# Second inverse of a delta-rule stage turned through four banks, with one earlier pick and a merged half-row exchange

**Trace summary.** How to read it: one execution, slowest core, us unless ns; L and a number is a source line. 1 busy time by engine, 2 the same in 40 slices (tenths; PEclk the granted TensorE clock), 3 DMA queues, 4 the chain that set the end, 5 groups by cost and what they waited for, 6 DMA issues and landing times.

```text
span 1345.0 us, 32167 instructions
## 1 busy us (share of the span) xinstructions
PE 1183.5 (88%) x13844; PEld 746.0 (55%) x13844; DVE 762.1 (57%) x1590; ACT 542.9 (40%) x945; POOL 333.9 (25%) x433
## 2 busy tenths in 40 slices
PE   7988999989889999999979566777767699999998
PEld 5654222322222225668454455555655699999997
DVE  4466999779879901332559984588546721121221
ACT  2214778667667773221665633322102211111111
POOL 3224100465730304001131501265201240001000
PEclk9989999989889999997859666555556799999999
DMA  9872211200300014100000000000005369988882
GB/s 334 225 181 93 83 33 34 53 27 24 72 22 22 29 34 175 61 0 1 0 3 0 2 3 3 4 4 4 5 4 180 116 239 397 342 292 295 295 302 76
DMA packets 71112, 136.91 MB, mean 102 GB/s; under 512 B 9337, under 2 KB 44988, under 8 KB 65084
## 3 DMA queue, kind: packets, MB, share of 16 engines
q1 hardware_dynamic: 67100, 122.50, 27.2%
q0 software_dynamic: 3872, 12.37, 2.5%
HBM read 108.53 MB, written 27.17 MB: 101 GB/s over the span
## 4 chain that ended last, share of the span: by engine, by line
PE 72%; DVE 11%; issue 6%; POOL 4%; ACT 4%; DMA 3%; SPq 0%; POOLq 0%; DVEq 0%; ACTq 0%
PE ps L1637 12%; PE ps L1276 7%; PE ps L1289 7%; PE ps L1650 6%; PE ps L1217 5%; PE ps L1339 4%; PE ps L1350 4%; PE ps L1385 3%; PE ps L1229 3%; PE ps L1489 2%; PE ps L1526 2%; PE ps L1559 2%; DVE arena L1692 2%; PE ps L1435 1%; PE ps L1612 1%
## 5 line engine op out<-in xcount | busy, mean ns | idle before, releaser
L1692 DVE TENSOR_REDUCE arena<-ps 128x1 f32<-128x512 f32 x512 | 327.0, 684 | 58.3 <-PE ps L1217 55.9
L957 ACT ACTIVATE arena<-ps 128x1024 f32<-128x1024 f32 x256 | 247.9, 1021 | 74.6 <-PE ps L1276 74.4
L1637 PEld LDWEIGHTS ps<-arena 128*128 128x128 f32 x1472 | 167.8, 192 | 3.0 <-issue 1.3
L1637 PE MATMUL ps<-arena 128*128 128x128 f32 x1472 | 168.2, 274 | 1.4 <-issue 0.9
L1289 PE MATMUL ps<-arena 128*32 128x512 f32 x1024 | 138.3, 612 | 0.6 <-ACT arena L957 0.6
L1276 PE MATMUL ps<-arena 98*128 98x512 bf16 (+1 forms) x512 | 136.8, 388 | 0.8 <-ACT arena L957 0.5
L1217 PE MATMUL ps<-arena 64*128 64x512 bf16 (+2 forms) x512 | 117.9, 394 | 8.9 <-DMA arena<-q_rest 5.1
L1144 ACT ACTIVATE arena<-ps 128x256 f32<-128x256 f32 x92 | 35.3, 383 | 204.7 <-PE ps L1637 204.7
L1217 PEld LDWEIGHTS ps<-arena 64*128 64x128 bf16 (+2 forms) x512 | 29.0, 93 | 159.8 <-DVE arena L1692 132.2
L2094 DVE TENSOR_TENSOR arena<-ps,arena 128x256 f32<-128x256 f32 x92 | 39.0, 424 | 137.7 <-ACT arena L1144 137.7
L699 POOL TENSOR_TENSOR rstd<-var_eps,minus_half 128x1 f32<-128x1 f32 x64 | 38.6, 604 | 247.1 <-DVE var_eps L1678 247.1
(11 more groups left out here) (248 smaller groups left out, 1681.0 us busy)
## 6 DMA issues: line engine op xcount, KB each, us to landing
arena<-in_ew SPq DMA_DIRECT2D x23, 2048.0 KB, 9.0
arena<-in_ew SPq DMA_DIRECT2D x23, 1024.0 KB, 11.4
arena<-in_x_t SPq DMA_DIRECT2D x4, 2048.0 KB, 13.9
xs_dram<-arena POOLq DMA_DIRECT2D x1, 5911.0 KB, 20.5
arena<-xs_dram SPq DMA_DIRECT2D x1, 4626.0 KB, 24.0
q_main<-arena SPq DMA_DIRECT2D x8, 512.0 KB, 6.2
arena<-q_main SPq DMA_DIRECT2D x8, 512.0 KB, 7.1
av_dram<-arena SPq DMA_DIRECT2D x16, 256.0 KB, 2.0
```

The source lines that it names most:

```text
L957: act.activation(prob[:, n % 2, 2 * g:2 * g + 2, :], ps[:, 2 * g:2 * g + 2, :], ACT.Exp, scale=DH ** -0.5).then_inc(exp_out, 1)
L1637: mm = pe.matmul(ps[:, m, (2 * half + i) * ET:(2 * half + i + 1) * ET], ew1[:, slot, c, col:col + P], xst[:, t % 2, c, :], start=(c == 0), ...
L1692: dve.tensor_reduce(mxq[:, m % 2, half, qt, c:c + 1], ps[:, bank, :], AX.X, ALU.max).then_inc(max_out, 1)
```

**Starting point.**

| what | value |
|---|---|
| median of 3 runs | 1346.25 us (1345.13 to 1347.05) |
| the profiled execution's own time | 1347.01 us |
| its span in the trace | 1345.0 us |
| PE busy | 1183.5 us, 88% |
| DVE busy | 762.1 us, 57% |
| ACT busy | 542.9 us, 40% |
| share of the chain that ended last: PE, DVE, issue | 72%, 11%, 6% |
| L1350, PE matmul, 128*128 128x256 f32, x256 | 55.9 us busy, mean 379 ns |

**Computes.**

```python
def step(state, inp):
    q_t, k_t, v_t, a_t, b_t = inp
    state = a_t[..., None, None] * state
    stored = jnp.einsum('bhij,bhj->bhi', state, k_t)
    delta = b_t[..., None] * (v_t - stored)
    state = state + jnp.einsum('bhi,bhj->bhij', delta, k_t)
    o_t = jnp.einsum('bhij,bhj->bhi', state, q_t)
    return (state, o_t)
_, outs = jax.lax.scan(step, state0, (qT, kT, vT, aT, bT))
```

**Patch.** The second inverse's four turns go to four PSUM banks (4 to 7) and not to two in alternation, and each waits for a count of finished row groups instead of all rows and the decayed keys; the wait for the decayed keys follows the turns. ScalarE copies three of the four turned parts and VectorE one; before, each copied two. The first `pick` of the second half (tile 8) goes from the middle of the first inverse's row 15 to a place in front of that row, `pick(9)` takes its old place, and `decayed_betas(1)` goes from behind `pick(12)` to a place in front of it. The four 32-row exchange matmuls of each output tile become one over 128 rows; `swap` is a 128 x 128 block permutation, so the sums are the same.

```diff
+        inv_ok = sem("inv_ok")
...
+        def inverse_bank(n):
+            return 4 + n % (2 if n < 4 else 4)
+
         def take_inverse(eng, n):
...
-                src = ps[:, 4 + n % 2, :].rearrange("p (i c) -> p c i", i=4)
+                src = ps[:, inverse_bank(n), :].rearrange("p (i c) -> p c i", i=4)
...
                         for n in range(4, 8) if t else ():
                             decay_rows_back(n, 4 + n % 2)
-                        for n in (4, 6) if t else range(4):
+                        if t:
+                            act.wait_ge(inv_ok, 4)
+                        for n in range(4, 7) if t else range(4):
                             take_inverse(act, n)
...
                 def turn_inverse(half):
-                    pe.wait_ge(gk_ok, half + 1)
+                    if half == 0:
+                        pe.wait_ge(gk_ok, 1)
                     for n in range(4 * half, 4 * half + 4):
-                        if n % 4 >= 2:
+                        if half:
+                            pe.wait_ge(inv_ok, n - 3)
+                        elif n >= 2:
                             pe.wait_ge(tt_out[n % 2], n // 2)
-                        turn_rows(t_u[:, half].rearrange("p i u j -> p (u j) i"), n, 4 + n % 2).then_inc(tt_mm, 1)
+                        turn_rows(t_u[:, half].rearrange("p i u j -> p (u j) i"), n, inverse_bank(n)).then_inc(tt_mm, 1)
                     for i in range(2):
                         pe.wait_ge(tt_out[i], 2 * half + 2)
+                    pe.wait_ge(gk_ok, half + 1)
...
-                    for b in range(B):
-                        r = slice(32 * b, 32 * b + 32)
-                        pe.matmul(ps[r, t % 4, 0:D], swap[r, r], comb_qs[r, t, :].rearrange("p (r e x) -> p e r x", r=4, e=2),
-                                  start=True, stop=False, skip_group_check=True)
+                    pe.matmul(ps[:, t % 4, 0:D], swap[:, :], comb_qs[:, t, :].rearrange("p (r e x) -> p e r x", r=4, e=2),
+                              start=True, stop=False, skip_group_check=True)
...
-                    inverse_row(0, i, after_products=(8,) if i == DH - 1 else ())
+                    inverse_row(0, i, after_products=(9,) if i == DH - 1 else ())
...
                     if i == 14:
                         inverse_lengths(3)
-                pick(9)
+                        pick(8)
                 pick(10)
                 dve.wait_ge(gd_ok, 1)
                 dve.wait_ge(c_mm, NT)
                 decayed_keys(0)
                 pick(11)
+                decayed_betas(1)
                 pick(12)
-                decayed_betas(1)
                 pick(13)
...
                         decayed_keys(1)
-                        for n in (5, 7):
-                            take_inverse(dve, n)
+                        take_inverse(dve, 7)
...
                             inverse_row(1, i)
+                            if i % 4 == 3:
+                                dve.engine_nop().then_inc(inv_ok, 1)
```

**Forecast.** The path was taken to run from VectorE's picks to the inverse's turns and copies, then TensorE in the output tiles, paced by instruction supply. 1.4 + 0.4 + 3.1 = 4.9 us off 1346.25 gave 1341.4 us, range 1337.0 to 1345.3.

**Outcome.** Change in run time: -0.38%.

The changed kernel takes 1342.05 us (median of 18 runs, 1336.39 to 1348.81), beside 1346.19 us for the kernel before in the same comparison (18 runs, 1342.04 to 1353.63). The ratio is 0.9962, 95% interval 0.9947 to 0.9978: 5.1 us faster by the ratio, 3.0 to 7.1 by the interval, 4.1 us by the medians.

A forecast was written before the change was run, and what follows sets the result against it.

The forecast's parts named there:

- the supply of TensorE's instructions in the output tiles: Output tiles: instruction supply, not execution, sets the pace; 6 of 136 matmuls fewer per tile give 3.1 us over 16 tiles.
- the prediction's aside: Output tiles: one exchange product over 128 rows is two instructions, some 0.44 us, where a tile spent about 0.84 us.
- the prediction's rival: Output tiles: if execution set the spacing, 16 x 0.4 = 6.4 us would come, more with fewer stands; no chance given.
- The picks: VectorE before the second inverse: the wait before tile 10 goes, tile 12's moves to tile 13; 1.4 us, all on the path.
- The turn: Second inverse's turns: no waits for banks, ScalarE's three serial copies end near 825.4 and not 825.75; 0.4 us.
- The way in which the time would have ended higher: Second inverse's turn: ScalarE's serial copies end later and stands of 1.5 us are added; about 1349.5 us, slower at 0.06.

**Why the prediction was nearly right, and which step was mis-sized.**

The forecast was 1341.4 us, 4.9 us less than before; measured were 1342.05 us and a ratio of 0.9962, 5.1 us less (3.0 to 7.1). The sum came out, but one of its three terms was too small.

**The main cause is the supply of TensorE's instructions in the output tiles.** The change takes 96 matmuls with their weight loads away from them, the largest part of the gain: 2.8 us by the fit of the times below. The prediction said that these tiles are paced by instructions and not by execution, so that the exchange's shorter time counts for nothing and only the 6 matmuls fewer of 136 count, 3.1 us. Two runs show the pacing. Streaming 384 columns in the merged exchange added 6.9 us of execution and 0.45 us to the stretch of the 16 tiles. Cutting the exchange of a tile into 16 products, where the kernel before has four, left TensorE's busy time at 45.2 us (44.8 before) and made the stretch 11.8 us longer, 31 ns per added matmul with its weight load; the whole kernel became slower than before, ratio 1.0068. The DMA records of the traces show the supply itself: instructions come in packets of 16 KiB, and each of the 112 times that TensorE stands in "issue" (waiting for nothing else that the profile shows) in the output tiles of the eight kernels ends 1.2 to 1.6 us after such a packet has landed. At 31 ns the 16 x 6 matmuls that the change saves are worth 3.0 us. The merged exchange alone, in the kernel before, gave a ratio of 0.9973 (0.9962 to 0.9985), 3.6 us by it (2.0 to 5.1). Two details of this step were off without harm. The exchange itself did not get shorter, as the prediction's aside assumed (0.44 us, taken from a stage with a granted clock of 1.00, where this one has 0.50): it takes 1.15 us a tile for 0.84. Had execution set the pace, the change would have lost 16 x 0.31 = 5.0 us here, and not gained 6.4 as the prediction's rival had it. And the 3.1 us rest on one spacing of the stands, 4.12 us; the mean of that trace, (1019.56 - 965.17) / 14 = 3.89 us, gives 2.9.

The size is less sure than the cause. With four products the stretch took 62.89, 60.71 and 60.46 us in three traces, with the merged one 60.41, 59.98 and 60.66: 1.0 us between the means, with a spread of 2.4 among like instructions, so the traces alone do not show the 3.0. And with four products put back into the changed kernel the ratio stayed at 0.9962 (0.9940 to 0.9984), which neither excludes 3 us nor shows them.

**The picks: right in mechanism and nearly in size.** The prediction took away one wait of VectorE, 1.4 us, and moved another from tile 12 to tile 13. Both are in the trace after: no wait before tiles 10 and 12, 1.40 us before tile 13. The way from row 14 to the second inverse's first row shrank from 34.18 to 32.51 us, and to 32.50 in a run with this part alone, so 1.7 us; over all eight traces it took 34.17 and 34.18 with the old picks and 32.50 to 32.52 with the new ones. That run's ratio, 0.9983 (0.9965 to 1.0002), fits but would not show it alone.

**The turn: the step that was mis-sized.** The prediction rightly said that the row counts release nothing early, and that only the waits for banks go; it ended the sum at the start of the next products, 0.4 us earlier. With a granted clock of 1.00 that part is exact: 4.80 us before, 4.39 after. But behind the first 126 or 127 of these products TensorE stands in issue, and that stand shrank too. From the first turn to its end the old turn took 8.78 and 8.49 us and the new one 6.87, 7.14 and 7.47 us with the turns at the higher clock (granted 1.00), and 9.82 and 9.81 against 8.62 us at the lower (0.50). The term is 1.2 to 1.5 us and not 0.4. The instruction packet that this stand waits for shows why: it lands 1.2 to 1.5 us before the stand's end in all eight traces, and with the new turn it starts earlier. Counted from the first turn, it starts after 5.84 and 5.86 us with the old one and 4.49, 4.51 and 5.15 with the new one at the higher clock, after 7.15 and 7.17 against 6.25 at the lower. With the old turn it starts 1.0 to 1.1 us after the first of the products, with the new one 0.1 to 1.0 us after it. That it is asked for ahead of the wait for the copies where it starts so early is argued from this, not shown.

So the terms are 1.7, 1.2 to 1.5 and about 3.0 us, some 6 us; with the 1.0 us that the traces have for the exchange they are some 4, and the measured 5.1 (3.0 to 7.1) fits either. The five ratios of the change, its parts alone and the kernels with a part put back, fitted as sums of three parts and weighted by their intervals (one over the half-width squared, as if independent, though they share runs of the kernel before), give 1.5 us for the picks, 1.7 for the turn and 2.8 for the exchange, with half-widths of 2.0, 2.6 and 1.3 us: the times alone tell only the exchange's part from nothing, and the other two parts rest on the traces.

**What the first pair of traces overstated.** The spans of the two traces, before and after, differ by 7.4 us. The products of the first half were 0.9 us shorter at a granted clock of 0.64 for 0.59, and the turned decays 1.0 us shorter at 1.00 (2.4 GHz) for 0.63 (0.83 is the mean of the decays with the turns behind them). The change leaves TensorE's work there as it was, and like kernels differ by as much: the four traces with the new picks and the new turn show 28.24 to 30.06 us and 3.15 to 4.44 us for the two stretches, the four with the old turn 29.36 to 31.07 and 4.17 to 4.44. So these 2 us need not come from the change. That they are chance is likely and not shown, since the shortest ones all have the new turn.

The way in which the time would have ended higher, ScalarE's three copies in series ending later and more stands behind them, did not come: they ended 818.37 + 3.58 - 817.61 = 4.3 us after the first turn began, the old ones 4.7 us after it.

**What to carry to other kernels.**

Where TensorE stands in issue at regular counts of instructions, price a change by the instructions that it removes or adds, and leave execution out as long as the stand is longer than what is added: here 31 ns per matmul and weight load, and nearly nothing for half as many columns again. Merge small products there even if the merged one runs longer. When a wait is shortened just ahead of such a stretch, follow the sum to the end of the next stand and not only to the start of the next product; and size a gain of 0.3% from several traces and a test that enlarges the cost, since like stretches differed by more than two microseconds between executions.

**What the runs showed of the hardware that was not expected.**

The stands come once in 128 matmuls with their 128 weight loads: between the stands that end at 976.42 and 980.54 in the trace before lie 27 + 2 + 2 + 6 + 91 = 128 matmuls. Their spacing hardly follows the work: 3.3 to 4.3 us with four products, 3.3 to 4.1 with the merged one, 3.9 to 4.1 in the later tiles with 50% more columns, 3.5 to 4.1 with 16 pieces. On the Trainium skill's page "Runtime: NRT & Kernel Launch", section "Instruction fetch mechanics", instructions are refilled in blocks of 256, which the count here bears out. It calls the cost of crossing a block mostly hidden; here 18.0 of 62.9 us went into the stands, and the measurement decides.

The spacing is made up of the round trip of one packet. In the output tiles of all eight traces, where a stand ends, the next packet starts 1.1 to 1.9 us later, takes 0.9 to 1.4 us, and the next stand ends 1.2 to 1.6 us after it has landed. What is in stock at the start of this stretch is little more than one packet: the first stand comes after 138 to 141 matmuls plus 128 for each packet that has landed in the stretch ahead of the one that ends it. The first five tiles with a merged exchange of 384 columns had no stand because each took 963.75 - 960.33 = 3.42 us, about as long as a packet, which came 3.4 to 3.9 us apart there.

One product over 128 rows with 256 columns in f32 takes longer between products of 32 rows (1.15 us for its two matmuls) than four products of 32 rows side by side with the same columns (0.84 us), both at a granted clock of 0.50.
